# A three-layer field-interaction kernel: half-size chunks, the first layer in three rounded terms, and scalings moved to ScalarE

### What does this kernel compute?

```python
B, F, D, S = 1024, 39, 16, 128          # rows, fields, depth, outputs of each layer
xk = x                                  # x: [B, F, D], float32
for idx in range(3):
    w = weights[idx].reshape(F, fk, S)  # fk = 39, 128, 128
    out = einsum('bid,bjd,ijs->bsd', x, xk, w) + bias[idx][None, :, None]
    outs.append(out); xk = out
return concatenate(outs[1:], axis=1).sum(axis=-1)   # [B, 256]
```

### What does the change do?

Chunks have 512 columns, so `o0_p` takes one PSUM bank and the third layer gets a bank of its own (`y2_p`). z and w0 are split into rounded high and low parts, and the first layer is three rounded matmuls a tile. ScalarE scales six groups of four fields, VectorE takes four groups (15 fields). GpSimd makes five adds a block; one VectorE instruction then sums the four parts of GpSimd's total and its own two. Third-layer batches are 32, 32, 32, 24 and 8 blocks. Loads are in more and other pieces: every shift tile has its own buffer, xn comes in two parts, w1 in five.

```diff
-CH = 1024
+CH = 512
-BATCH = 32
+BATCHES = (32, 32, 32, 24, 8)
-ACT_GROUPS = (1, 3, 6, 8)
+ACT_GROUPS = (0, 2, 3, 5, 7, 8)
 RING = 5
-ZR, XR = 3, 2
-POOL_OPS = 6
+ZR = 3
+ADDS = len(ACT_GROUPS) - 1
-PE_PAIRS = {24 + 7 * t: t for t in range(NT)}
-DVE_PAIRS = {10 + 7 * t: t for t in range(NT)}
-PE_G = 7
+PE_PAIRS = {9 + 4 * t: t for t in range(NT)}
+DVE_PAIRS = {4 * t: t for t in range(NT)}
+ACT_HIGH = {4 * t + 2: t for t in range(NT)}
+DVE_LOW = {4 * t + 4: t for t in range(NT)}
+PE_G = 9
-ACT_O0 = 7 * NQ + 3
-DVE_O0 = 7 * NQ + 5
+ACT_O0 = 3 * NQ + 6
+DVE_O0 = 3 * NQ + 7
+DVE_FOLD = 6
-ACT_G = 8
+ACT_G = 1
...
 # sync engine: order of the first loads
-            load_shifts(0, range(XR, NT))
-            sp.dma_start(xn[:, :, :], xt).then_inc(xn_in, 16)
+            sp.dma_start(xn[:, 0:BPC, :], xt[:, 0:BPC, :]).then_inc(xn_in[0], 16)
+            load_xa(1)
+            for t in range(NT):
+                load_shifts(1, t)
+            sp.dma_start(xn[:, BPC:NB, :], xt[:, BPC:NB, :]).then_inc(xn_in[1], 16)
             sp.wait_ge(ones_set, 2)
...
-            sp.wait_ge(ones_in, 2 * GB * 16)
...
 # GpSimd, for every block b
+                total = parts[:, b % 2, 0:4, :].rearrange("p f s -> p (f s)")
+                if b >= 2:
+                    pool.wait_ge(o1t_ready, b - 1)
+                pool.wait_ge(t_ready, (ADDS + 1) * b + 2)
+                pool.tensor_tensor(total, tm[:, 0, :], tm[:, 1, :], ALU.add).then_inc(pool_done, 1)
+                for k in range(2, ADDS + 1):
+                    pool.wait_ge(t_ready, (ADDS + 1) * b + k + 1)
+                    pool.wait_ge(pool_done, b * ADDS + k - 1)
+                    pool.tensor_tensor(total, total, tm[:, k, :], ALU.add).then_inc(pool_done, 1)
...
 # ScalarE
+            def make_high(c, t):
+                u, p = c * NT + t, rows_of(t)
+                act.wait_ge(z_ready, u + 1)
+                if u >= ZR:
+                    act.wait_ge(z_used, u - ZR + 1)
+                act.activation(zh[0:p, u % ZR, :], z[0:p, u % ZR, :], ACT.Copy).then_inc(zh_ready, 1)
...
 # VectorE
+            def make_low(c, t):
+                u, p = c * NT + t, rows_of(t)
+                dve.wait_ge(zh_ready, u + 1)
                 if u >= ZR:
                     dve.wait_ge(z_used, u - ZR + 1)
+                dve.tensor_tensor(zl[0:p, u % ZR, :], z[0:p, u % ZR, :], zh[0:p, u % ZR, :].bitcast(f32),
+                                  ALU.subtract).then_inc(zl_ready, 1)
+
+            def fold(b):
+                dve.wait_ge(pool_done, (b + 1) * ADDS)
+                dve.wait_ge(mac_done, (b + 1) * ND)
+                if b >= 2:
+                    dve.wait_ge(g_summed, b - 1)
+                dve.tensor_reduce(out=o1t[:, b % 2, :], in_=parts[:, b % 2, :, :].rearrange("p f s -> p s f"),
+                                  axis=mybir.AxisListType.X, op=ALU.add).then_inc(o1t_ready, 1)
...
 # TensorE, first layer
-                pe.wait_ge(z_ready, u + 1)
-                for h in range(2):
-                    mm = pe.matmul(o0_p[:, h * HB:(h + 1) * HB], w0s[0:p, t, :], z[0:p, u % ZR, h * HB:(h + 1) * HB],
-                                   start=(t == 0), stop=(t == NT - 1))
-                mm.then_inc(z_used, 1)
+                pe.wait_ge(zl_ready, u + 1)
+                if t == 0 and c:
+                    pe.wait_ge(o0l_ready, c)
+                high, low = zh[0:p, u % ZR, :], zl[0:p, u % ZR, :]
+                pe.matmul(o0_p[:, :], w0h[0:p, t, :], high, start=(t == 0), stop=False)
+                pe.matmul(o0_p[:, :], w0l[0:p, t, :], high, start=False, stop=False)
+                pe.matmul(o0_p[:, :], w0h[0:p, t, :], low, start=False, stop=(t == NT - 1)).then_inc(z_used, 1)
```

More of the change, by code:

```diff
@@ L17 @@
 FX = F + 1
-BATCH = 32
-NBATCH = NB // BATCH
-YB = BATCH * GB
+BATCHES = (32, 32, 32, 24, 8)
+ENDS = [sum(BATCHES[:k + 1]) for k in range(len(BATCHES))]
+YB = max(BATCHES) * GB
+W1P = 8
 NQ = -(-F // 4)
-ACT_GROUPS = (1, 3, 6, 8)
+ACT_GROUPS = (0, 2, 3, 5, 7, 8)
 DVE_GROUPS = tuple(q for q in range(NQ) if q not in ACT_GROUPS)
 RING = 5
-ZR, XR = 3, 2
-POOL_OPS = 6
+ZR = 3
+ADDS = len(ACT_GROUPS) - 1
 SLOTS = BPC * NQ
@@ L36, with batch_of, w1_part @@
 ND = len(DVE_FIELDS)
-PE_PAIRS = {24 + 7 * t: t for t in range(NT)}
-DVE_PAIRS = {10 + 7 * t: t for t in range(NT)}
-PE_G = 7
-PE_LAYER2 = {9 + n: range(5 * n, min(5 * n + 5, F)) for n in range(8)}
-ACT_O0 = 7 * NQ + 3
-DVE_O0 = 7 * NQ + 5
-ACT_Y2 = 17
-ACT_G = 8
+PE_PAIRS = {9 + 4 * t: t for t in range(NT)}
[3 more added lines that the diff above has]
+PE_G = 9
+PE_LAYER2 = {12 + n: range(6 * n, min(6 * n + 6, F)) for n in range(7)}
+ACT_O0 = 3 * NQ + 6
+DVE_O0 = 3 * NQ + 7
+DVE_FOLD = 6
+ACT_Y2 = 20
+ACT_G = 1
 def rows_of(t):
     return min(REP, SHIFTS - REP * t) * F
+def batch_of(b):
+    k = next(k for k, end in enumerate(ENDS) if b < end)
+    return k, b - (ENDS[k] - BATCHES[k])
+def w1_part(q):
+    return slice(W1P * q, min(W1P * q + W1P, F))
+NW = -(-F // W1P)
 def macs(g):
@@ L78, in cin_kernel @@
         w2s = sb("w2s", [128, F, S])
-        w0s = sb("w0s", [R3, NT, S])
+        w0h = sb("w0h", [R3, NT, S], f32r)
+        w0l = sb("w0l", [R3, NT, S], f32r)
         bias = sb("bias", [128, 3])
@@ L85, in cin_kernel @@
         xd = sb("xd", [128, 2, BPC, GB, FX])
-        xa = sb("xa", [R3, CH])
-        xs = sb("xs", [R3, XR, CH])
+        xa = sb("xa", [R3, 2, CH])
+        xs = sb("xs", [R3, NT, CH])
         z = sb("z", [R3, ZR, CH])
+        zh = sb("zh", [R3, ZR, CH], f32r)
+        zl = sb("zl", [R3, ZR, CH], f32r)
         o0h = sb("o0h", [128, 2, CH], f32r)
@@ L91, in cin_kernel @@
         tm = sb("tm", [128, len(ACT_GROUPS), HB])
-        su = sb("su", [128, HB])
-        hs = sb("hs", [128, 2, S])
-        acc = sb("acc", [128, 2, 2, S])
+        y2 = sb("y2", [128, YB])
+        parts = sb("parts", [128, 2, 6, S])
         o1t = sb("o1t", [128, 2, S])
         gs = sb("gs", [128, FX, YB])
-        y2 = sb("y2", [128, YB])
         w1raw = gs[:, 0:F, 0:S]
+        w0s = gs[0:R3, 0:NT, S:2 * S]
         w0b = tm[0:R3, 0:2, :].rearrange("p a b -> p (a b)")[:, 0:NT * S].rearrange("p (t s) -> p t s", t=NT)
@@ L104, in cin_kernel @@
         o0_p = ctx.enter_context(nc.psum_tensor("o0_p", [128, CH], f32))
-        w1_in = [sem(f"w1_in{q}") for q in range(3)]
+        y2_p = ctx.enter_context(nc.psum_tensor("y2_p", [128, HB], f32))
+        w1_in = [sem(f"w1_in{q}") for q in range(NW)]
         w2_in, w0_in, bias_in, b1_in = sem("w2_in"), sem("w0_in"), sem("bias_in"), sem("b1_in")
-        ones_in, xa_in, xn_in = sem("ones_in"), sem("xa_in"), sem("xn_in")
+        ones_in, xn_in = sem("ones_in"), [sem(f"xn_in{k}") for k in range(2)]
+        xa_in = [sem(f"xa_in{k}") for k in range(2)]
         xd_in = [sem(f"xd_in{k}") for k in range(2)]
-        xs_in = [sem(f"xs_in{k}") for k in range(XR)]
+        xs_in = [sem(f"xs_in{t}") for t in range(NT)]
         zeroed, ones_set = sem("zeroed"), sem("ones_set")
         w0_ready, w1h_ready, b2_ready = sem("w0_ready"), sem("w1h_ready"), sem("b2_ready")
-        w1l_ready = [sem(f"w1l_ready{q}") for q in range(3)]
-        z_ready, z_used = sem("z_ready"), sem("z_used")
+        w1l_ready = [sem(f"w1l_ready{q}") for q in range(NW)]
+        z_ready, zh_ready, zl_ready, z_used = sem("z_ready"), sem("zh_ready"), sem("zl_ready"), sem("z_used")
+        w0h_ready, w0l_ready, o1t_ready = sem("w0h_ready"), sem("w0l_ready"), sem("o1t_ready")
         o0h_ready, o0l_ready = sem("o0h_ready"), sem("o0l_ready")
@@ L123, in low_weights @@
             eng.wait_ge(w1h_ready, q + 1)
-            eng.tensor_tensor(w1l[:, 13 * q:13 * q + 13, :], w1raw[:, 13 * q:13 * q + 13, :],
-                              w1h[:, 13 * q:13 * q + 13, :].bitcast(f32), ALU.subtract).then_inc(w1l_ready[q], 1)
+            at = w1_part(q)
+            eng.tensor_tensor(w1l[:, at, :], w1raw[:, at, :], w1h[:, at, :].bitcast(f32), ALU.subtract)\
+               .then_inc(w1l_ready[q], 1)
         block = ctx.enter_context(nc.Block())
@@ L131, in load_xa, with load_shifts @@
             def load_xa(c):
-                if c:
[L133 to L145, removed]
+                if c >= 2:
+                    sp.wait_ge(z_ready, (c - 1) * NT)
+                for r in range(REP):
+                    sp.dma_start(xa[F * r:F * r + F, c % 2, :], xr[0:F, c * CH:(c + 1) * CH]).then_inc(xa_in[c % 2], 16)
+            def load_shifts(c, t):
+                if c:
+                    sp.wait_ge(z_ready, (c - 1) * NT + t + 1)
+                for r in range(rows_of(t) // F):
+                    k = REP * t + r
+                    sp.dma_start(xs[F * r:F * r + F, t, :], xr[k:k + F, c * CH:(c + 1) * CH]).then_inc(xs_in[t], 16)
             def load_diagonal(c):
@@ L152, in load_diagonal, with store_y1, store_y2 @@
                                  xt[D * b:D * b + D, c * BPC:(c + 1) * BPC, :]).then_inc(xd_in[c % 2], 16)
-            def store(k):
-                sp.wait_ge(g_ready, (k + 1) * BATCH)
```

(155 more changed lines are left out.)

### What does the profiler show before the change?

One profiled execution on the slowest core, in us unless ns is written; L12 is line 12 of the kernel. 1 busy time (PEld: TensorE's weight loads), 2 busy tenths in 40 slices (PEclk: granted clock), 3 DMA queues, 4 the chain that ended last, 5 costly groups with the idle time before them and its releaser, 6 DMA issues.

```text
span 1280.0 us, 18401 instructions
## 1 busy us (share of the span) xinstructions
PE 1226.1 (96%) x4856; PEld 916.1 (72%) x4856; DVE 980.6 (77%) x3076; ACT 664.7 (52%) x2200; POOL 811.6 (63%) x777
## 2 busy tenths in 40 slices
PE   3679999999999999999999999999999999999997
PEld 1357777777787777777777777777778777777886
DVE  1467988879748797979776797897975879797881
ACT  1234656565535655556553565655553555555661
POOL 3245867667636676758664586666763667685771
PEclk9889999999999999999999999999999999999998
DMA  8642120212102121221302213021210312120000
GB/s 204 175 114 61 46 76 16 61 46 76 46 10 75 46 76 46 61 60 46 76 5 63 63 45 77 16 61 46 74 47 5 80 45 74 47 61 16 1 1 8
DMA packets 49751, 72.11 MB, mean 56 GB/s; under 512 B 26254, under 2 KB 33919, under 8 KB 49519
## 3 DMA queue, kind: packets, MB, share of 16 engines
q1 hardware_dynamic: 43008, 67.61, 19.9%
q10 hardware_dynamic: 6639, 3.34, 1.2%
HBM read 69.86 MB, written 1.05 MB: 55 GB/s over the span
## 4 chain that ended last, share of the span: by engine, by line
PE 84%; ACT 4%; DMA 3%; DVE 3%; issue 2%; SPq 2%; POOL 2%; ACTq 0%; POOLq 0%
PE p L377 20%; PE p L379 20%; PE p L378 20%; PE o_p L353 14%; PE o_p L399 6%; PE g_p L389 5%; ACT tm L243 2%; DMA xs<-xr 2%; DVE acc L320 2%; ACT o0h L232 1%; POOL su L204 1%; DVE z L297 1%; DMA tm<-w 1%; SPq L172 1%; SPq L135 1%
## 5 line engine op out<-in xcount | busy, mean ns | idle before, releaser
L320 DVE SCALAR_TENSOR_TENSOR acc<-p,xn,acc 128x128 f32<-128x128 f32 x2688 | 741.9, 342 | 209.1 <-PE p L379 208.0
L243 ACT ACTIVATE tm<-p,xn 128x128 f32<-128x128 f32 x2048 | 586.0, 369 | 546.1 <-PE p L379 504.2
L377 PE MATMUL p<-w1h,o0h 128*128 128x512 f32 (+1 forms) x1280 | 577.7, 451 | 23.0 <-DVE acc L320 14.7
L204 POOL TENSOR_TENSOR su<-su,tm 128x512 f32<-128x512 f32 x256 | 349.0, 1363 | 290.0 <-ACT tm L243 287.0
L379 PE MATMUL p<-w1h,o0l 128*128 128x512 f32 (+1 forms) x1280 | 501.5, 392 | 0.0
L378 PE MATMUL p<-w1l,o0h 128*128 128x512 f32 (+1 forms) x1280 | 500.6, 391 | 0.0
L377 PEld LDWEIGHTS p<-w1h,o0h 128*128 128x128 f32 x1280 | 242.2, 189 | 109.0 <-issue 26.2
L378 PEld LDWEIGHTS p<-w1l,o0h 128*128 128x128 f32 x1280 | 243.2, 190 | 76.3 <-issue 25.1
L379 PEld LDWEIGHTS p<-w1h,o0l 128*128 128x128 f32 x1280 | 241.9, 189 | 51.9
L353 PE MATMUL o_p<-z,w0s 117*128 117x512 f32 (+1 forms) x448 | 216.3, 607 | 23.2 <-DVE z L297 23.2
L200 POOL TENSOR_TENSOR su<-tm 128x512 f32<-128x512 f32 x128 | 164.5, 1285 | 101.4 <-ACT tm L243 101.4
(11 more groups left out here) (17 smaller groups left out, 106.7 us busy)
## 6 DMA issues: line engine op xcount, KB each, us to landing
xs<-xr SPq DMA_DIRECT2D x320, 156.0 KB
xa<-xr SPq DMA_DIRECT2D x48, 156.0 KB
gs<-w ACTq DMA_DIRECT2D x3, 832.0 KB, 14.6
xn<-xt SPq DMA_DIRECT2D x1, 2496.0 KB, 11.2
xd<-xt SPq DMA_DIRECT2D x128, 19.5 KB, 2.0
out<-gs SPq DMA_DIRECT2D x4, 128.0 KB, 1.8
out<-y SPq DMA_DIRECT2D x4, 128.0 KB, 1.8
w0s<-w ACTq DMA_DIRECT2D x2, 136.5 KB
```

The source lines that it names most:

```text
L204: pool.tensor_tensor(su[:, :], su[:, :], tm[:, k, :], ALU.add).then_inc(pool_done, 1)
L243: mul = act.activation(tm[:, k, S * j:S * j + S], p_p[g % RING][:, S * j:S * j + S], ACT.Copy, scale=xn[:, b, i:i + 1])
L320: dve.scalar_tensor_tensor(out=dst, in0=src, scalar=xn[:, b, i:i + 1], in1=dst if n else b1row[:, :], op0=ALU.mult, op1=ALU.add)\
L377: pe.matmul(dst, high, wh, start=True, stop=False)
```

### How long did it take before?

| | us | share of the span |
|---|---|---|
| median of three runs | 1283.46 | |
| profiled execution | 1281.78 | |
| its span | 1280.0 | |
| PE (TensorE matmul) busy | 1226.1 | 96% |
| PEld (weight load) | 916.1 | 72% |
| DVE (VectorE) | 980.6 | 77% |
| ACT (ScalarE) | 664.7 | 52% |
| POOL (GpSimd) | 811.6 | 63% |

### What was expected?

The prediction took TensorE to bound the kernel, busy for 318.5 of 320 us. From 1,283 us it took 36 for the first layer, 20 for the start and 10 for the end, added 8 for waits: 1,225 us, range 1,200 to 1,255.

### Did it help?

Change in run time: +6.3%.

The changed kernel takes 1364.89 us (median of four runs, 1362.64 to 1365.76) against 1283.54 us of the kernel before in the same comparison: ratio 1.0632, 95% interval 1.0619 to 1.0646. It is 6.3% slower, on the other side of the forecast of 1,225 us.

What follows compares the result with a forecast made beforehand.

Steps and rivals of the forecast that it cites:

- VectorE ... by estimate 7.8 us a block: VectorE's load: it loses 8 of 23 multiply-adds, gains the fold and subtractions, 7.8 us against TensorE's 9.2 a block.
- 8 us for new waits: Balance of the engines: with everything in order and a ring of five banks, new waits add 8 us.
- strongest way to the other side: ScalarE's 8.5 us and VectorE's z-to-low-part chain block each other; block 10 us, kernel 1,320 us; slower given 0.09.
- The start: Kernel start: half-size chunks, xn in two parts and earlier shifts remove most of TensorE's early idling, gaining 20 us.
- The three-term first layer: First layer on TensorE: six rounded matmuls take 1.40 us where float32 took 1.72 per 1,024 columns; 36 us less.
- The last batch: Kernel end: 78 third-layer records after the last block take 19 us; with 64 columns half goes, 10 us.

### Why was the prediction wrong?

**The main cause.** The change gives VectorE 448 instructions with two SBUF inputs (224 products, 224 subtractions of 512 columns) in place of 112 products of 1,024 columns, and GpSimd's adds hold them up. One takes about 0.68 us alone and up to 1.84 us while GpSimd adds. In all they take 423 us instead of 448 x 0.68 = 305, so 118 us of VectorE's time are waiting; by the same reckoning the products of the kernel before waited 37 us. With GpSimd's adds cut to 128 of 512 columns (the sums of the others are left out), and no instruction of VectorE changed, 111 of the 118 us vanished and the kernel fell from 1364.9 to 1266.3 us, below the 1283 us of before. The Trainium skill, SBUF — State Buffer, "Who interferes with whom", says that such a VectorE instruction and a GpSimd instruction reading SBUF use one shared read interface and that the later one is blocked. The traces agree: a subtraction of 64 columns, 0.205 us at its shortest, took 0.648 us on average. The same section of the Trainium skill says that on trn2 a reduction never contends. The traces agree with that too: the fold, a reduction, took 1.54 us with whole adds and with short ones.

**The path to TensorE.** In this kernel's order of VectorE's instructions the fold stood, once a chunk, behind one subtraction and one product. TensorE, with nothing else ahead of it in its own order, waited 74.2 us in all for the depth sum that needs the fold. Behind some of these waits the clock cost more. Windows of three microseconds behind four of them (busy us of the five engines, then granted clock, DMA share, GB/s), for waits of 3.55 us (ended at 618.4 us), 3.56 us (463.7), 2.44 us (136.7) and 2.42 us (658.0):

```profile
619.00:622.00 3.00, 3.00 (x8) 2.34 (x8) 2.39 (x7) 1.34 (x6) 1.02 (x1) 0.51 0.04 14
...
464.00:467.00 3.00, 3.00 (x14) 2.35 (x14) 3.00 (x10) 1.66 (x6) 1.29 (x1) 1.00 0.12 38
...
138.00:141.00 3.00, 3.00 (x8) 2.33 (x8) 2.36 (x4) 2.07 (x6) 1.21 (x1) 0.50 0.04 14
...
659.00:662.00 3.00, 3.00 (x15) 2.41 (x14) 3.00 (x7) 1.77 (x6) 1.37 (x2) 1.00 0.11 33
```

Where the granted clock was 0.50 or 0.51, the 1.2 GHz level, matmuls followed each other at 0.43 us; at 1.00 they did so at the usual 0.23. The clock fell behind three of the four waits of 3.6 us and behind six of the 22 of 2.4 us, so the length of a wait alone doesn't decide it here. From 60 to 1,335 us the granted clock was 0.98 on average, with short adds 1.00 (60 to 1,240 us); by estimate that is some 20 to 25 us (0.02 of 1,275 us). The order alone is worth 46 us, this clock included: with the fold one slot earlier, ahead of the subtraction and the product, the kernel took 1319.1 us. The remaining 53 us to 1266.3 are put down to VectorE's time and not its order, for with the products and subtractions spread over the chunk, five slots apart and none in a slot with the fold, it took 1317.0 us. No run had the fold earlier and the adds short together.

**The step that failed: "VectorE ... by estimate 7.8 us a block", and 8 us for new waits.** The estimate of VectorE's load fits the instructions as they are alone; what they wait for GpSimd it put at nothing, and gave no reason. With short adds VectorE was busy 1011 / 128 = 7.9 us a block; in the changed kernel 1117 / 128 = 8.7. The rows to have read were in the trace of the kernel before: a product of 1,024 columns had a mean of 1.535 us, and 1.206 at its shortest.

```profile
L297 DVE TENSOR_TENSOR z<-xs,xa 117x1024 f32<-117x1024 f32 (+1 forms) x112 | 171.8, 1535 | 29.5 <-DMA xs<-xr 29.5
...
L297 DVE TENSOR_TENSOR z<-xs,xa x112: 1206/1418/3014, 16.5 to 1166.6; 117x1024 f32<-117x1024 f32 x96, 78x1024 f32<-78x1024 f32 x16
```

Against the 8 us allowed for all new waits stand the 98.6 us that went when the adds were cut.

**The prediction's strongest way to the other side** named VectorE's chain from a product to its low part, and a block of 10 us. Between the third layer's batches a block took 9.6 to 9.8 us (231 to 235 us for 24 blocks), against 8.9 with short adds and 9.0 before the change. But it also named ScalarE, and wrongly: with only the subtraction shortened to 64 columns, and ScalarE's 24 scalings a block left as they are in the changed kernel, the kernel took 1282.0 us.

**What held.** The start: the fourth depth sum came at 87.2 us instead of 106.6, a gain of 19.4 for the 20 forecast. The three-term first layer: about 30.4 us cheaper than float32, for the 36 forecast, by two runs in which TensorE hardly waits for the fold (1296.7 us with the float32 first layer put back, 1266.3 with short adds).

**What else was missed, about 49 us.** With short adds the kernel still took 41 us more than the forecast of 1,225, and the 8 us of waits in that sum were hardly used there. The last batch gained 2.6 us instead of 10: 78 records of 64 columns took 16.90 us, 78 of 256 had taken 19.47. The granted clock was 0.50 there against 0.88 before the change, and weight loads were busy all the time; 78 records of 192 columns, in the batch ahead of it, took 13.9 us at a clock of 1.00, so the loss of the gain is put down to the clock. Why it stayed at the lower level no run shows. That extra batch of 24 blocks put its 13.9 us of third-layer work into the middle, and the forecast has no term for it. The first layer gave 5.6 us less than forecast. And 31 turns from one chunk to the next, instead of 15, cost about 0.8 us each against 0.4 before, by estimate 18 us more; most of it is an idle of 0.55 us whose releaser the trace doesn't name. Together these are about 45 of the 49 us.

### What carries over to other kernels?

An engine's estimate has to be made from the mean of a row under the load that the new kernel will have. The gap between a row's shortest and mean time showed here which instructions wait inside their own record, where no list of waits shows it. Before more instructions with two SBUF inputs go to VectorE, look at what GpSimd does in the same slots. In a pipeline of in-order engines, spare time in the average doesn't help the one instruction that the busiest engine waits for: put it ahead of work that nobody needs yet.

### What did the runs show of the hardware that was not expected?

The wait for GpSimd didn't shrink with the instruction: cutting the subtraction to an eighth of its columns took its shortest record from 0.67 to 0.205 us, but its mean only from about 0.88 to 0.65 us in the same stretch. Multiply-adds with a PSUM input were untouched by it: 339 ns with whole adds on GpSimd, 340 with short ones. The last batch with 64 columns ran at a granted clock of 0.50 from end to end, and its weight loads took 332 ns each; with 256 columns, in the kernel before, the clock was 0.88 and a load 211 ns. A fourth of the columns thus took 87% of the time (16.90 / 19.47).
